# Who asks for the experts' bias rows: the scalar engine's queue instead of SP's

### What does this kernel compute?

```
probs = softmax(x @ Wg + bg)            # x here: layernorm of the residual stream
idx   = argmax(probs); p = probs[idx]
h     = relu(x @ We[idx] + be[idx])     # be: one row of 512 per expert
x     = x + tanh(g_ffn[0]) * h * p
```

### What does the change do?

SP issues only the loads of x. ACT waits for the routing, issues the bias loads of tiles 0 to 6, and then starts on its first normalization. In each of the next 64 tiles it issues, behind the clip of tile n, the bias load of tile n+7; ahead of it stands a wait on the previous tile's bias semaphore, which by then has been reached, as DVE used that bias.

```diff
@@ SP
-            def load_bias(n, k):
-                e = sp.value_load(expert_of[0:1, bass.ds(n, 1)], min_val=0, max_val=EXPERTS - 1)
-                sp.dma_start(bias[k][:], t["L0_ffn_be"][bass.ds(e, 1), :].squeeze(0).partition_broadcast(P)
-                             ).then_inc(bias_loaded[k], 16)
-
             def tile(i, k, left):
                 if left >= AHEAD:
                     wait_apart(sp, stored[k - 1], 16 * (i + (k > 0)), passed)
                     load(i * BUFFERS + k + AHEAD, (k + AHEAD) % BUFFERS)
-                    load_bias(i * BUFFERS + k + AHEAD, (k + AHEAD) % BUFFERS)
...
-            load(0, 0)
-            for n in range(1, AHEAD):
+            for n in range(AHEAD):
                 load(n, n)
-                load_bias(n - 1, n - 1)
-            load_bias(AHEAD - 1, AHEAD - 1)
             tiles_in_turn(sp, tile)
@@ ACT
+            def load_bias(n, k):
+                e = act.value_load(expert_of[0:1, bass.ds(n, 1)], min_val=0, max_val=EXPERTS - 1)
+                act.dma_start(bias[k][:], t["L0_ffn_be"][bass.ds(e, 1), :].squeeze(0).partition_broadcast(P)
+                              ).then_inc(bias_loaded[k], 16)
+
+            for made, n in routed:
+                act.wait_ge(made, n)
+            for n in range(AHEAD):
+                load_bias(n, n)
             normalize(1, 0, 0)
             normalize(1, 1, 1)
             turn_hi(0, 0)
...
                 act.wait_ge(biased, n + 1)
                 act.activation(inner[k % 2][:], inner[k % 2][:], ACT.Relu).then_inc(clipped, 1)
+                if left >= AHEAD:
+                    wait_apart(act, bias_loaded[k - 1], 16 * (i + (k > 0)), passed)
+                    load_bias(i * BUFFERS + k + AHEAD, (k + AHEAD) % BUFFERS)
```

### What did one profiled run look like?

How to read it: one execution, slowest core, us unless ns; L and a number is a source line. 1 busy time by engine, 2 the same in 40 slices (tenths; PEclk the granted TensorE clock), 3 DMA queues, 4 the chain that set the end, 5 groups by cost and what they waited for, 6 DMA issues and landing times. The chain is left out here.

```text
span 1526.4 us, 26253 instructions
## 1 busy us (share of the span) xinstructions
PE 1418.1 (93%) x7489; PEld 1046.6 (69%) x7490; DVE 1062.3 (70%) x2166; ACT 775.5 (51%) x1711; POOL 670.2 (44%) x1062
## 2 busy tenths in 40 slices
PE   7999987999999999999999998749999985999698
PEld 6888764777777777777777775538788773676365
DVE  5586645666676666676666776468887782899798
ACT  3321114555565555555555555445555542777654
POOL 0022232443435543435533443526666664454586
PEclk9999987999999999999999999869999997999799
DMA  6899861121112121021221023377887785764055
GB/s 207 240 284 303 267 187 48 42 75 55 38 66 74 69 75 47 35 74 68 75 75 47 34 75 111 138 223 218 235 232 236 226 237 207 211 200 119 32 204 207
DMA packets 105780, 213.41 MB, mean 140 GB/s; under 512 B 9776, under 2 KB 24112, under 8 KB 105712
## 3 DMA queue, kind: packets, MB, share of 16 engines
q1 hardware_dynamic: 94912, 176.96, 37.7%
q0 software_dynamic: 10800, 35.60, 6.0%
HBM read 132.34 MB, written 80.19 MB: 139 GB/s over the span
## 5 line engine op out<-in xcount | busy, mean ns | idle before, releaser
L958 ACT ACTIVATE attend_weights<-attend_score,attend_shift 120x512 f32<-120x512 f32 x256 | 172.5, 691 | 68.8 <-DVE attend_shift L1089 68.8
L1327 POOL TENSOR_SCALAR attend_minus_mean<-attend_row_sum 128x1 f32<-128x1 f32 x64 | 16.1, 252 | 342.1 <-DVE attend_x L1174 341.9
L1089 DVE TENSOR_REDUCE attend_shift<-attend_score 120x4 f32<-120x2048 f32 x64 | 146.1, 2282 | 3.0 <-PE attend_score L834 3.0
L1061 DVE TENSOR_TENSOR attend_x_t_lo<-attend_turns,attend_x_t_hi 128x512 fp32r<-128x512 f32 x128 | 86.8, 688 | 74.7 <-ACT attend_x_t_hi L940 74.7
L940 ACT ACTIVATE attend_x_t_hi<-attend_turns 128x512 fp32r<-128x512 f32 x128 | 74.7, 599 | 100.3 <-PE attend_turns L797 100.2
L135 PE MATMUL experts_sums<-expert_w,experts_x_t_lo 128*128 x284 | 119.7, 421 | 1.3 <-DVE experts_x_t_lo L1483 1.3
L137 PE MATMUL experts_sums<-expert_w,experts_x_t_hi 128*128 x284 | 113.0, 398 | 0.0
L136 PE MATMUL experts_sums<-expert_w,experts_x_t_hi 128*128 x284 | 112.9, 398 | 0.0
L135 PE MATMUL attend_sums<-wo_hi,attend_out_t_lo 128*128 128x512 f32 x256 | 104.0, 406 | 6.0 <-DVE attend_out_t_lo L1082 6.0
L135 PE MATMUL attend_sums<-attend_x_t_hi,wq_lo 128*128 128x512 f32 x256 | 106.6, 416 | 1.4 <-DVE attend_x_t_lo L1061 1.4
L135 PE MATMUL attend_sums<-wg_hi,attend_x_t_lo 128*128 128x512 f32 x256 | 106.2, 415 | 0.9 <-DVE attend_x_t_lo L1061 0.9
(11 more groups left out here) (280 smaller groups left out, 3937.9 us busy)
## 6 DMA issues: line engine op xcount, KB each, us to landing
experts_x<-routed SPq DMA_DIRECT2D x71, 258.0 KB, 3.6
experts_bias<-in_L_ffn_be SPq DMA_DIRECT2D x71, 256.0 KB, 4.2
attend_x<-in_x SPq DMA_DIRECT2D x16, 1024.0 KB, 5.6
out_x<-x SPq DMA_DIRECT2D x32, 512.0 KB, 2.8
x<-results SPq DMA_DIRECT2D x15, 1028.0 KB, 8.0
raw<-in_x SPq DMA_DIRECT2D x8, 1024.0 KB, 8.7
prepare_raw<-in_x SPq DMA_DIRECT2D x8, 1024.0 KB, 8.6
expert_raw<-in_L_ffn_We SPq DMA_DIRECT2D x8, 1024.0 KB, 7.5
```

Source lines behind the costliest of these rows:

```text
L958: act.activation(weights[0:KEYS, m % 2, g, :], score[0:KEYS, g, :], ACT.Exp, bias=shift[0:KEYS, m % 2, g:g + 1], accum_out=total[0:KEYS, m ...
L1061: dve.tensor_tensor(lo, turns[:, bank], hi.bitcast(F32), ALU.subtract).then_inc(S["turn_done"], 1)
L1089: dve.tensor_reduce(shift[0:KEYS, m % 2, :], score[0:KEYS], AX_X, ALU.max, negate=True).then_inc(S["shifted"], 1)
L1327: pool.tensor_scalar(minus_mean1[:, i:i + 1], row_sum1[:, i:i + 1], -1.0 / D, None, ALU.mult).then_inc(S["mean1_made"], 1)
```

### What were the times without the change?

| | |
|---|---|
| median of 3 runs | 1527.32 us (1526.62 to 1528.3) |
| the profiled execution's own time | 1528.21 us |
| span of its trace | 1526.4 us |
| busy, share of the span | PE 93%, DVE 70%, ACT 51%, POOL 44% |
| experts' stage, first normalization to last store's issue | 1012 to 1265 us |
| DMA share in 25 us windows from 1025 to 1250 us | 0.73 to 0.86 |
| PE busy in those windows | 23.64 to 25.00 of 25 us |
| granted TensorE clock, 1005 to 1025 us and then to 1250 us | 0.60, 1.00 |

### What did the forecast say?

The prediction took PE, almost without a gap, and the two-tile loop through ACT's clip as the bound: 9 to 17 us over the tiles, plus 4 us at the start, less 1 to 2 us, about 16 us: 1543 us, range 1528 to 1568 us.

### Did it help?

Slower: a run takes 0.62% more time than it did.

| | before | after |
|---|---|---|
| median of 4 runs each, side by side | 1526.97 us (1522.99 to 1528.3) | 1535.32 us (1534.1 to 1536.85) |
| ratio after to before | | 1.0062, 95% interval 1.0046 to 1.0078 |
| the profiled execution's own time | 1528.21 us | 1535.51 us |
| span of its trace | 1526.4 us | 1532.9 us |

The account below looks back on a forecast made before the run.

Parts of the forecast that it names:

- the register read and the issue behind the clip: ACT's sequencer, between clip and next high part: a step of 1.08 us, 0.54 us hidden while the clip runs, about 0.54 left.
- the loop clip, high part, normalization, turn, products, clip: Experts' stage, closing over two tiles: (0.54 - slack) / 2, 0.14 to 0.27 us a tile, 9 to 17 us over 64 tiles.
- its slack: Between the end of ACT's normalization and PE's load of it, straight behind PE's products: at most 0.27 us.
- the tile of 3.22 us, read in one place: Experts' stage: ACT's 1.81 us from clip's start to normalization's end, plus 1.41 us waiting for the next clip.
- seven register reads and issues stand ahead of ACT's first normalization: Start of experts' stage: seven bias steps, 7.6 us, move that normalization from 1012.15 to about 1016 us, 4 us more.
- SP's first issue as the sign that the routing was done: Start of experts' stage: routing is done about 1 us before SP's first issue, near 1008.3 us.
- SP's queue, with half the work, ends some waits for x: ACT's waits for x behind the first, 7.7 us in all, of which 1 to 2 us are counted as gained.
- Had nothing of the step been hidden, 1563 us: Slower end: the one-tile loop through DVE, 2.65 us plus 1.08 us, takes 3.73 us, the kernel some 1563 us.
- Faster through x alone on SP's queue, 1521 us: Step wholly under clip and slack, first issues free, 7.7 us of waits for x ended: 1521 us; chance of faster 0.09.

### Why the forecast held in direction and came out twice too large

The forecast was 1543 us, 16 us slower; measured were 1535.32 us, 8.35 us slower (ratio 1.0062, 1.0046 to 1.0078). The main cause of the outcome is that ACT, which looks half idle, now issues transfers at two places from which its next work starts. Behind each clip this costs 5.9 us over the tiles (first to last clip 240.6 us against 234.7 us), and ahead of the first normalization 4.5 us (last scatter to first clip 26.4 us against 21.9 us). Each part was shown alone. With the first seven bias loads given back to SP, the second normalization came 13.5 us after the last scatter's issue, as before (18.9 us in the changed kernel), and the tiles stayed at 240.3 us; with only those seven on ACT, the kernel took 4.7 us more than before; with the issue moved ahead of the wait for the clip, the tiles fell from 240.6 to 236.2 us.

**The forecast: the register read and the issue behind the clip are half hidden under it, and 0.54 us are left. Right, a little small.** The high part, ACT's next instruction, moved from 0.54 to 1.07 us behind the clip's start in the first eight tiles, 0.53 us. In the later tiles ACT stands idle longer ahead of it, 0.69 us on average (42.0 us in 61 tiles) instead of 0.43 us, so that about 0.8 us are left. A tile of the changed kernel from that part, its timeline:

```profile
1056.20 0.63 ACT L1539 ACTIVATE experts_inner<-experts_inner 128x512 f32<-128x512 f32 x1 [1.05 <-DVE experts_inner L1496]
1057.03 0.35 ACTq L1520 DMA_DIRECT2D experts_bias<-in_L_ffn_be  x1
1057.49 0.60 ACT L1516 ACTIVATE experts_x_t_hi<-experts_turns 128x512 fp32r<-128x512 f32 x1 [0.65 <-issue]
```

**The forecast: the loop clip, high part, normalization, turn, products, clip closes over two tiles, so this costs 0.14 to 0.27 us a tile and 9 to 17 us over 64 tiles. Here the sum was mis-sized.** The loop and its slack are right: in the first eight tiles the cost is 0.97 us, 0.12 us each, and the tiles alternate between 3.24 and 3.45 us, as a loop over two tiles does. The price per tile holds later too, as long as it is taken from a tile that nothing else delays: tiles 8 to 62 of the changed kernel take 3.47 us on average, 0.24 us above 3.23 us. What failed is that the tile of 3.22 us, read in one place, was taken for all 64. The kernel before needs 3.35 us on average (234.67 us for 70 tiles), and ACT's delay fills time that was lost there anyway. Tiles 8 to 34 cost 3.86 us, 0.14 us each: before, they had taken 89.64 us, 2.4 us more than 27 tiles of 3.23 us, and 3.7 of the 6.3 us of waits for x lie there. From about tile 35 the tiles of the kernel before take 3.36 us. They are held by another loop, DVE's moments and POOL's scalars and scatter. The window 1165 to 1172 us of the kernel before, DVE's timeline, then POOL's:

```profile
1165.75 0.18 DVE L1494 BATCH_NORM_AGGREGATE experts_moments<-experts_stats 128x2 f32<-128x6 f32 x1 [0.68 <-POOL experts_x L1437]
...
1169.12 0.18 DVE L1494 BATCH_NORM_AGGREGATE experts_moments<-experts_stats 128x2 f32<-128x6 f32 x1 [0.69 <-POOL experts_x L1437]
```

```profile
1165.33 0.27 POOL L1437 TENSOR_SCALAR experts_x<-experts_moments,experts_x 128x1 f32<-128x1 f32 x1 [0.21 <-POOL experts_x L1435]
1166.40 1.13 POOL L1441 DMA_INDIRECT results<-experts_x,experts_to  x1 [0.81 <-DVE experts_moments L1494]
1167.60 0.23 POOL L1433 TENSOR_SCALAR experts_spread<-experts_moments 128x1 f32<-128x1 f32 x1
1167.92 0.57 POOL L1435 TENSOR_TENSOR experts_x<-experts_spread,minus_half 128x1 f32<-128x1 f32 x1
1168.70 0.27 POOL L1437 TENSOR_SCALAR experts_x<-experts_moments,experts_x 128x1 f32<-128x1 f32 x1 [0.21 <-POOL experts_x L1435]
1169.76 1.13 POOL L1441 DMA_INDIRECT results<-experts_x,experts_to  x1 [0.80 <-DVE experts_moments L1494]
```

What DVE waited for there between 1028 and 1240 us, before, then after:

```profile
DVE experts_moments L1494 <- POOL experts_x L1437: 25.1, 37, 2.3
```

```profile
DVE experts_moments L1485 <- POOL experts_x L1437: 0.7, 2, 0.5
```

From one scatter to the next, 1166.40 to 1169.76 us, POOL needs 3.36 us. DVE's wait for POOL, 25.1 us in 37 tiles, is all but gone in the changed kernel: by the traces, the delay on ACT took the place of a wait that was there anyway; no run varies POOL's work to test it. Tiles 35 to 62 cost 1.83 us, 0.07 us each. The last seven, of which only the first has an issue behind it, took 0.7 us less than before. Together it was 5.9 us instead of the 9 to 17 us of the forecast.

**The forecast: seven register reads and issues stand ahead of ACT's first normalization and make it 4 us later. The size came out, in part by luck.** The first normalization was forecast 15.8 us after the last scatter's issue and came after 15.82 us (11.96 us before), the first clip 4.5 us later than before. But the way there was another. The forecast took SP's first issue as the sign that the routing was done, and let ACT begin 1 us ahead of it and end at 15.7 us. SP also waits 2.2 us for rows of zeros that it has written itself, which ACT doesn't: ACT began 2.78 us ahead of SP and was free after 14.17 us. The remaining time the forecast left out: the first x, issued behind three bias loads of 256 KB and among four more, took 6.33 us to be there instead of 2.85 us, and the second came so late that the second normalization is 5.4 us later than before. A run with seven issues of 32 bytes on ACT, and the real loads on SP, had both x in time and a first normalization that waited for the issues alone.

**The forecast: SP's queue, with half the work, ends some waits for x, 1 to 2 us gained. Wrong.** They vanished from the changed kernel's trace (6.3 us to none, 1028 to 1240 us), but because ACT comes later to each x: x is issued 6.1 us ahead of its normalization on average, not 4.2 us, and lands after 3.6 us in both (tiles 8 to 61). With the issue moved to where it costs ACT almost nothing, the waits were back at 10.8 and 12.7 us, above the 6.3 and 3.7 us of the two traces of before, and the tiles took 1.4 to 2.3 us more. The Trainium skill says on the page DMA: Bandwidth & Descriptors, under Issuing engines are not separate DMA queues, that transfers issued by different engines run on the same 16 DMA engines and interleave, and that only the issuing sequencer's time is saved. The runs agree: between 1028 and 1240 us x takes 3.5 to 3.6 us to land (median) in the three traces with both on SP's queue, 3.4 to 3.5 us in the three with the bias on ACT's queue and the issue behind the clip, and 3.7 and 4.0 us in the two with the issue ahead of the clip. SP's time, all that could be saved, bounded no tile: already before, SP stood waiting for stores for 53 us of these 212 us (139 us after), and in every trace x is issued 5.4 to 5.9 us, on average, behind the start of the store that frees its buffer.

**The ways out at either end.** Had nothing of the step been hidden, 1563 us: the unhidden part was 0.53 us and later about 0.8 us of a step of 1.08 to 1.19 us, so this didn't come about. Faster through x alone on SP's queue, 1521 us (ending ACT's 7.7 us of waits for x behind the first would give 1519.6 us): even with both costs of ACT undone (first seven on SP, the rest ahead of the clip) the kernel took 1527.16 us against 1523.93 us of before, ratio 1.0025 (1.0012 to 1.0038).

**What stays open.** The two stretches sum to 10.4 us and the medians differ by 8.35 us; the interval of the ratio, some 7 to 12 us, holds both. That the first trace of before ended its earlier stage 4 us later than the others was chance: a second one reached that point at 995.24 us. Of the 3 to 4 us that remain with both costs undone, the tiles show 1.4 to 2.2 us, and in these ACT's own issue holds up three clips by 1.2 us together; the rest, and why x lands later, weren't found.

### What carries over to other kernels?

An engine's idle time says where an issue may stand, not that it may stand anywhere: behind the clip, from which the next tile's work starts, it delayed ACT's next instruction by 0.53 us and more, and ahead of the wait for the clip, where 1.4 us were idle, by almost nothing. Before a price per tile is multiplied, look at tiles from several parts of the stage: here the later half was held by another loop, and of 0.24 us a tile only 0.07 us came through. Where transfers start a stage, issue first what the first work needs: bias loads ahead of x made the first x 3.5 us slower to land. And when an issue moves to another engine, look at which waits stood ahead of it on the old one: the moment of SP's first issue was set by a wait that ACT doesn't have.

### What did the runs show of the hardware?

- ACT's sequencer runs ahead of its engine: the issue that follows the normalization in the program went out at 1053.63 us, 0.06 us before that normalization started. Behind the clip of the changed kernel it went out at 1026.30 us, 0.68 us after that clip's start and 0.05 us after its end.
- A register read with an issue took 1.08 us on SP in the kernel before (1011.55 to 1012.63 us), and (7.46 - 0.35) / 6 = 1.19 us on ACT in the changed kernel, the 0.35 us being the last issue itself; with 32 bytes instead of 256 KB it took (8.68 - 0.35) / 6 = 1.39 us, so the smaller transfer was not the faster issue.
- With three bias loads of 256 KB ahead of it and four beside it the first x (258 KB) was there after 6.33 us, with none ahead of it after 2.85 us.
- PE's granted clock was 0.50 (1.2 GHz) at the start of its work in this stage, behind 18.72 us of idling, and 1.00 (2.4 GHz) by 1022 us; a product took 0.63 us, then 0.39 us.
- Of two equal executions of the kernel before, one reached the experts' stage at 1000.19 us and the other at 995.24 us; only stretches measured from the stage's own beginning could be compared at the size of this change.
